# Expert routing: tokens turned by plain transposes, their variance from VectorE's statistics instruction, centring done on the pooled inputs

## The chip, the core and the metric

The program runs on one core of a Trainium2 chip. The metric is the time of one execution in device microseconds (us), from the first to the last of the core's work; lower is better. The engines are TensorE (PE for its products, PEld for its weight loads), VectorE (DVE), ScalarE (ACT), GpSimd (POOL) and SyncE (SP, which issues transfers). They run side by side and wait for each other on semaphores.

## The reference, cut to what matters

Three layers follow each other on `x` of 32 batches, 128 channels and 1024 tokens: a convolution-like recurrent layer, an attention layer, and a layer of 64 experts. The change is in the third, where each expert picks the 8 tokens of a batch for which its gate is highest (E = 64, K = 8):

```python
t = t + _L1_ffn_ref(_ln_t(t), gate_w, gate_b, weight1, weight2)   # _ln_t: over channels, eps 1e-5

def _L1_ffn_ref(x, gate_w, gate_b, weight1, weight2):
    logits = jnp.einsum('bsd,ed->bse', x, gate_w) + gate_b
    probs = jax.nn.softmax(logits, axis=1)
    vals, idx = jax.lax.top_k(probs.transpose(0, 2, 1), K)
    ...
    pooled = jnp.einsum('bked,bke->bed', gathered, topv)      # gathered: the chosen tokens of x
    h = jnp.concatenate([pooled.transpose(1, 0, 2), ones], axis=-1)
    h = jax.nn.gelu(jnp.einsum('ebd,edh->ebh', h, weight1), approximate=False)
    ...
```

The input of the experts is layer-normalised over the 128 channels: mean taken away, divided by the root of the variance plus 1e-5.

## The kernel before, in words

`build` calls the stages one after the other: `load_and_norm`, `rnn_layer`, `build_mask`, `attention`, `route`, `experts`, `combine`. Each stage is a block of its own: the next one starts when all engines have ended the last. The change touches `route` alone. All of `route` is unrolled: each engine has its own list of instructions, written out by hand, and starts them strictly in that order.

`route` goes over the 32 batches in 16 pairs. A pair `j` passes three iterations: `it = j`, `j + 1` and `j + 2`, so that in a middle iteration three pairs are worked on. `x_sb` holds the tokens with channels on the partitions; a batch is 8 slices of 128 tokens.

- In iteration `it` the two batches of pair `it` are turned (`pe_t1`, 4 products to a PSUM tile `ps_rt0` or `ps_rt1`): the slice is the stationary operand, the moving one is `centre` = identity minus 1/128, so the product turns the slice and takes the channel mean away. ScalarE copies each PSUM tile to `raw` (`act_raw`, 4 copies a pair), and squares a batch of it into `sq` (`act_sq`). VectorE sums the squares (`dve_var`: `ss`, then `ve` = sum/128 + 1e-5), GpSimd raises `ve` to the power -0.5 (`rs`). `pe_t1` of a batch waits until ScalarE has copied the tile of the batch before. TensorE also makes the gate logits of the pair (`pe_logits`, 16 products of 64 columns with `gate_c`, the centred gate).
- In iteration `it + 1` VectorE scales the logits by `rs` (`dve_scale`, tile `lt`), TensorE turns them (`pe_turn`), ScalarE adds the bias (`act_lg`), VectorE finds the eight largest (`MAX8`) and marks them (`MATCH_REPLACE8`), ScalarE takes the exponentials (`act_exp`), VectorE keeps the marked ones, and ScalarE divides by the sum (`act_weights`: `wn`). GpSimd stores `wn` to HBM for the last stage.
- In iteration `it + 2` TensorE turns `wn` in two halves (`pe_t3`, halves 0 and 1, both into the one tile `ps_rv`); VectorE multiplies each half by `rs` out of that tile (`dve_wnt`, `wn_t`). So half 1 cannot be turned before VectorE has done half 0. Then `pe_pool` sums `raw` with the weights `wn_t` into `ps_rw` (16 products), and ScalarE copies the sum to `pooled`.

The order in one iteration: TensorE does `pe_t1` for both batches of pair `it`, `pe_t3` half 0 of pair `it - 2`, `pe_turn` of `it - 1`, `pe_t3` half 1, `pe_logits` of `it`, `pe_pool` of `it - 2`. VectorE does `dve_scale` of `it - 1`, `dve_var` of the first batch, `dve_wnt` half 0, `dve_var` of the second batch, `dve_wnt` half 1, then the eight largest and the weights of `it - 1`. ScalarE does the copies and squares of `it`, then logits, exponentials and weights of `it - 1`, then `pooled` of `it - 2`.

Of the kernel before, what the change touches and what calls it, by code (L numbers as in the profile page):

```python
# [24 lines left out]
ACT = mybir.ActivationFunctionType  # L25
AX_X = mybir.AxisListType.X

B, C, L = 32, 128, 1024
# [5 lines left out]
E, H, TOPK = 64, 512, 8  # L34
KE = H // 128
Q = 128
NQ = L // Q
# [1170 lines left out]
def route(nc, d, x_sb, pooled):  # L1208

    NP = B // 2  # L1210
    GONE = -3.0e38
    with ExitStack() as ctx:
        st = Store(nc, ctx)
        ident = st.sb("ident_r", [128, 128])
        mean_w = st.sb("mean_r", [C, C])
        centre = st.sb("centre", [C, C])
# [2 lines left out]
        gate_b = st.sb("gate_b", [2 * E, 1])  # L1219
        half_neg = st.sb("half_neg_r", [Q, NQ])  # L1220
        ve = st.sb("ve", [Q, NQ])
        ss = st.sb("ss", [Q, NQ])
        rs = [st.sb(f"rs{p}", [Q, NQ, 2]) for p in range(3)]
        raw = [st.sb(f"raw{p}", [Q, NQ, C]) for p in range(6)]
        sq = st.sb("sq", [Q, NQ, C])
        lt = st.sb("lt", [Q, NQ, 2 * E])
        lg = st.sb("lg", [2 * E, L])
        ex = st.sb("ex", [2 * E, L])
# [5 lines left out]
        ps_t = [st.ps(f"ps_rt{i}", [128, 512]) for i in range(2)]  # L1234
# [3 lines left out]
        ps_w = st.ps("ps_rw", [128, 512])  # L1238
# [5 lines left out]
        gate_ready = st.sem("gate_ready")  # L1244
        t1_done = st.sem("t1_done")
        raw_ready = st.sem("raw_ready")
        sq_ready = st.sem("sq_ready")
        ss_ready = st.sem("ss_ready")
        ve_ready = st.sem("ve_ready")
        rs_ready = st.sem("rs_ready")  # L1250
        half_ready = st.sem("half_ready")
# [12 lines left out]
        t3_done = st.sem("t3_done")  # L1264
        wnt_ready = st.sem("wnt_ready")
        pool_done = st.sem("pooled_done")
        pooled_read = st.sem("pooled_read")

        def factor(j, h):
# [7 lines left out]
        with nc.Block() as block:  # L1277
            @block.sync
            def _(sp):
                for dst, name in ((ident, "c_ident"), (mean_w, "c_mean"), (gate_w, "L1_ffn_gate_w"),  # L1280
                                  (gate_b, "L1_ffn_gate_b")):
                    sp.dma_start(dst[:], d[name]).then_inc(loaded, 16)


            def pe_t1(pe, b):

                for h in range(2):
                    if b:
                        pe.wait_ge(raw_ready, 2 * b - 1 + h)
                    for i in range(4):  # L1290
                        j = 4 * h + i
                        last = nc.tensor.matmul(ps_t[h][:, i * C:(i + 1) * C], x_sb[:, b, j * Q:(j + 1) * Q],
                                                centre[:], start=(i == 0), stop=True, skip_group_check=True)
                    last.then_inc(t1_done, 1)

            def pe_logits(pe, j):

                if j:
                    pe.wait_ge(lt_ready, 2 * j)
                for h in range(2):  # L1300
                    for i in range(4):
                        k = 4 * h + i
                        for q in range(2):
                            at = i * 2 * E + q * E
                            last = nc.tensor.matmul(ps_l[h][:, at:at + E], x_sb[:, 2 * j + q, k * Q:(k + 1) * Q],
                                                    gate_c[:], start=(i == 0 and q == 0), stop=True,
                                                    skip_group_check=True)
                    last.then_inc(lgt_done, 1)

            def pe_turn(pe, j):  # L1310

                for h in range(2):
                    pe.wait_ge(lt_ready, 2 * j + 1 + h)
                    if j:
                        pe.wait_ge(lg_ready, 2 * j - 1 + h)
                    for i in range(4):
                        last = nc.tensor.transpose(ps_u[h][:, i * Q:(i + 1) * Q], lt[:, 4 * h + i, :], ident[:])
                    last.then_inc(tr_done, 1)

            def pe_t3(pe, j, h):  # L1320

                if h == 0:
                    pe.wait_ge(wn_ready, j + 1)
                if h or j:
                    pe.wait_ge(wnt_ready, 2 * j + h)
                for i in range(4):
                    k = 4 * h + i
                    last = nc.tensor.transpose(ps_v[:, i * Q:(i + 1) * Q], wn[j % 2][:, k * Q:(k + 1) * Q], ident[:])
                last.then_inc(t3_done, 1)

            def pe_pool(pe, j):

                pe.wait_ge(wnt_ready, 2 * j + 2)
                if j:
                    pe.wait_ge(pooled_read, j)
                for q in range(2):
                    for k in range(NQ):
                        last = nc.tensor.matmul(ps_w[:, q * E:(q + 1) * E], raw[(2 * j + q) % 6][:, k, :],
                                                wn_t[:, k, q * E:(q + 1) * E], start=(k == 0 and q == 0),
                                                stop=(k == NQ - 1), skip_group_check=True)  # L1340
                last.then_inc(pool_done, 1)

            @block.tensor
            def _(pe):
                pe.wait_ge(loaded, 64)
                pe.wait_ge(centre_ready, 1)
                nc.tensor.matmul(ps_w[:, 0:E], centre[:], gate_w[:]).then_inc(gate_done, 1)
                pe.wait_ge(gate_ready, 1)
                for it in range(NP + 2):
                    if it < NP:  # L1350
                        pe_t1(pe, 2 * it)
                        pe_t1(pe, 2 * it + 1)
                    if it >= 2:
                        pe_t3(pe, it - 2, 0)
                    if 1 <= it <= NP:
                        pe_turn(pe, it - 1)
                    if it >= 2:
                        pe_t3(pe, it - 2, 1)
                    if it < NP:
                        pe_logits(pe, it)  # L1360
                    if it >= 2:
                        pe_pool(pe, it - 2)


            def dve_var(dve, b):
                dve.wait_ge(sq_ready, b + 1)
                if b:
                    dve.wait_ge(ve_ready, b)
                nc.vector.tensor_reduce(ss[:], sq[:], AX_X, ALU.add).then_inc(ss_ready, 1)
                dve.wait_ge(ss_ready, b + 1)  # L1370
                if b:
                    dve.wait_ge(rs_ready, b)
                nc.vector.tensor_scalar(ve[:], ss[:], 1.0 / C, 1e-5, ALU.mult, ALU.add).then_inc(ve_ready, 1)

            def dve_scale(dve, j):
                dve.wait_ge(rs_ready, 2 * j + 2)
# [53 lines left out]
            def act_raw(act, b):  # L1430
                for h in range(2):
                    act.wait_ge(t1_done, 2 * b + 1 + h)
                    if h == 0 and b >= 6:
                        act.wait_ge(pool_done, b // 2 - 2)
                    nc.scalar.copy(raw[b % 6][:, 4 * h:4 * h + 4, :], ps_t[h][:].rearrange("t (i c) -> t i c", c=C)
                                   ).then_inc(raw_ready, 1)

            def act_sq(act, b):
                act.wait_ge(raw_ready, 2 * b + 2)
                if b:  # L1440
                    act.wait_ge(ss_ready, b)
                nc.scalar.activation(sq[:], raw[b % 6][:], ACT.Square).then_inc(sq_ready, 1)

            def act_lg(act, j):
                for h in range(2):
                    act.wait_ge(tr_done, 2 * j + 1 + h)
                    if h == 0 and j:
                        act.wait_ge(gone_ready, j)
                    nc.scalar.activation(lg[:, h * 512:(h + 1) * 512], ps_u[h][:], ACT_ID, bias=gate_b[:, 0:1]
                                         ).then_inc(lg_ready, 1)  # L1450
# [10 lines left out]
            def act_weights(act, j):  # L1461
# [4 lines left out]
                    act.wait_ge(t3_done, 2 * j - 2)  # L1466
                nc.scalar.mul(wn[j % 2][:], wt[:], sml[:, 2:3]).then_inc(wn_ready, 1)

            def act_pooled(act, j):
                act.wait_ge(pool_done, j + 1)  # L1470
                nc.scalar.copy(pooled[:, :, 2 * j:2 * j + 2].rearrange("c e b -> c b e"),
                               ps_w[:, 0:2 * E].rearrange("c (b e) -> c b e", e=E)).then_inc(pooled_read, 1)

            @block.scalar
            def _(act):
                act.wait_ge(loaded, 64)
                for it in range(NP + 2):
                    for q in range(2):
                        if it < NP:
                            act_raw(act, 2 * it + q)  # L1480
                            act_sq(act, 2 * it + q)
                    if 1 <= it <= NP:
                        act_lg(act, it - 1)
                        act_exp(act, it - 1)
                        act_weights(act, it - 1)
                    if it >= 2:
                        act_pooled(act, it - 2)


            @block.gpsimd  # L1490
# [326 lines left out]
```

## Time and profile before

| what | us |
|---|---|
| median of 3 runs | 3007.92 (3005.14 to 3011.26) |
| the profiled execution, its time | 3010.03 |
| its span, first to last instruction | 3007.3 |
| `route`, iterations 0 to 2 | 35.99 |
| `route`, iterations 3 to 14 | 160.95 |
| `route`, from iteration 15 to its last copy | 32.85 |

The span is cut at the starts of `pe_t1` in iterations 0, 3 and 15. `route` is thus 229.8 of the 3007.3 us. Over the whole span TensorE is busy 93%, ScalarE 68%, VectorE 58%. These shares mix stages with different limits; what the change is worth is read inside `route`. In the rows below, the busy time of an instruction overlaps its successor's a little on each engine, so the distance from start to start is the better measure of a stream.

### The profile page before, as it was taken

To read this page: it belongs to the slowest core of one execution; us is meant where nothing else is said; L and a number is where in the kernel's file an instruction comes from. 1 tells how busy PE (TensorE), PEld (TensorE's weight loads), DVE (VectorE), ACT (ScalarE), POOL (GpSimd) and SP (SyncE) were. 2 spreads that over 40 slices of the span, in tenths; PEclk is the share of its full clock that TensorE was granted. 3 is DMA by queue.
4 is the path that set the end of the run, shared out by engine and by line. 5 is a ranking of instruction groups with operands and counts; after the bars stand their busy time and mean duration, and the time that the engine had idled before them with its cause. 6 is when DMAs were issued, how large, how long until landed. Compare 5 with 4: busy or idle time off the path is not lost. (4 is left out here: it accounts for less than half of the span.)

```text
span 3007.3 us, 152845 instructions
## 1 busy us (share of the span) xinstructions
PE 2788.6 (93%) x64703; PEld 2524.1 (84%) x64703; DVE 1736.9 (58%) x9555; ACT 2053.2 (68%) x6698; POOL 719.7 (24%) x1225
## 2 busy tenths in 40 slices
PE   0699999999999999999999999995999999899775
PEld 0699999999999999999999999994888888899331
DVE  6555555555555555555555555545777778566115
ACT  4477777777777777777777777763888888566100
POOL 0122222222222222222222222222111111232000
PEclk9999999999999999999999999997999999999558
DMA  6000000000000000000000000001111110001768
GB/s 251 3 4 5 5 5 5 5 5 5 5 5 5 5 5 5 5 5 5 5 5 5 5 5 5 5 4 44 36 36 36 36 36 16 31 36 43 254 234 333
DMA packets 64107, 116.04 MB, mean 39 GB/s; under 512 B 24480, under 2 KB 30176, under 8 KB 63296
## 3 DMA queue, kind: packets, MB, share of 16 engines
q1 hardware_dynamic: 50800, 86.80, 8.1%
q10 hardware_dynamic: 10320, 11.09, 1.2%
q8 instruction: 508, 8.32, 1.2%
q0 software_dynamic: 2304, 8.39, 0.7%
q14 instruction: 175, 1.43, 0.2%
HBM read 79.51 MB, written 26.35 MB: 35 GB/s over the span
## 5 line engine op out<-in xcount | busy, mean ns | idle before, releaser
L574 DVE CUSTOM_DVE_ANT_1 h_parts<-ps_ta,h_parts 128x64 f16<-128x64 f32 x1024 | 230.0, 225 | 659.7 <-ACT ps_ta L494 658.6
L492 ACT ACTIVATE h_parts<-ps_ha,z_undo 128x64 f16<-128x64 f32 x1024 | 318.3, 311 | 319.6 <-PE ps_ha L414 282.9
L414 PE MATMUL ps_ha<-h_parts,w_hi 128*128 128x32 f16 x8192 | 519.5, 177 | 0.1
L414 PE MATMUL ps_ha<-h_parts,w_lo 128*128 128x32 f16 x8192 | 514.8, 176 | 0.0
L414 PE MATMUL ps_hb<-h_parts,w_lo 128*128 128x32 f16 x8192 | 514.8, 176 | 0.0
L414 PE MATMUL ps_hb<-h_parts,w_hi 128*128 128x32 f16 x8192 | 514.5, 176 | 0.0
L414 PEld LDWEIGHTS ps_ha<-h_parts,w_hi 128*128 128x128 f16 x8192 | 395.1, 96 | 62.4 <-issue 52.3
L414 PE MATMUL ps_ha<-h_parts,w_hi_s 128*128 128x32 f16 x8192 | 368.9, 176 | 0.5 <-DVE none L574 0.5
L414 PE MATMUL ps_hb<-h_parts,w_hi_s 128*128 128x32 f16 x8192 | 359.6, 176 | 0.0
L414 PEld LDWEIGHTS ps_hb<-h_parts,w_hi 128*128 128x128 f16 x8192 | 349.8, 96 | 0.0
L414 PEld LDWEIGHTS ps_ha<-h_parts,w_lo 128*128 128x128 f16 x8192 | 349.7, 96 | 0.0
L414 PEld LDWEIGHTS ps_hb<-h_parts,w_lo 128*128 128x128 f16 x8192 | 349.6, 96 | 0.0
L574 DVE CUSTOM_DVE_ANT_1 h_parts<-ps_tb,h_parts 128x64 f16<-128x64 f32 x1024 | 230.0, 225 | 181.5 <-ACT ps_tb L494 180.6
L492 ACT ACTIVATE h_parts<-ps_hb,z_undo 128x64 f16<-128x64 f32 x1024 | 322.1, 315 | 0.0
L611 POOL TENSOR_TENSOR ln_t<-sm 32x8 f32<-32x8 f32 x128 | 25.3, 197 | 1148.8 <-DMA sm<-rows 1148.8
L494 ACT ACTIVATE ps_tb<-ps_hb,z_undo 128x64 f32<-128x64 f32 x1024 | 295.8, 289 | 0.0
L414 PEld LDWEIGHTS ps_ha<-h_parts,w_hi_s 128*128 128x128 f16 x8192 | 284.6, 96 | 2.1 <-DVE none L574 0.8
L494 ACT ACTIVATE ps_ta<-ps_ha,z_undo 128x64 f32<-128x64 f32 x1024 | 285.5, 279 | 0.0
L414 PEld LDWEIGHTS ps_hb<-h_parts,w_hi_s 128*128 128x128 f16 x8192 | 277.2, 96 | 0.0
L620 POOL TENSOR_TENSOR ln_t<-ln_t,half_neg 32x8 f32<-32x8 f32 x128 | 209.5, 1636 | 180.3 <-DVE ln_t L548 180.3
L563 DVE SCALAR_TENSOR_TENSOR mem<-memp 32x1 f32<-32x1 f32 x1024 | 207.2, 202 | 5.4
L378 PE MATMUL ps_ha<-inp_lo,i_hi 128*128 128x128 f16 x1024 | 185.4, 219 | 0.0
(275 smaller groups left out, 7869.2 us busy)
## 6 DMA issues: line engine op xcount, KB each, us to landing
w<-in_w SPq DMA_DIRECT2D x32, 1024.0 KB
x_sb<-in_x SPq DMA_DIRECT2D x8, 2048.0 KB, 22.9
r_b<-s_ln SPq DMA_DIRECT2D x32, 512.0 KB, 3.5
out_y<-x_sb SPq DMA_DIRECT2D x32, 512.0 KB, 6.3
s_wn<-wn POOLq DMA_DIRECT2D x16, 512.0 KB, 3.0
wn_c<-s_wn ACTq DMA_DIRECT2D x16, 512.0 KB, 4.8
sm<-rows SPq DMA_DIRECT2D x384, 1.0 KB, 2.0
w_stage<-in_L_conv_w_hh SPq DMA_DIRECT2D x1, 1024.0 KB, 5.2
```

The source lines that it names most:

```text
L378: last = nc.tensor.matmul(ps_h[half][odd][:, p, m % 2], w[:, k, m * 128:(m + 1) * 128], steps, start=False, stop=False, skip_group_check=True)
L414: ins = nc.tensor.matmul(ps_h[half][i][:, p, m % 2, s // 2, :], w[:, k, m * 128:(m + 1) * 128], hx[q][:, k, r, :], start=False, stop=last, ...
L492: nc.scalar.activation(h_hi[p][:, 2 * half:2 * half + 2, s, :], z, ACT.Tanh, scale=z_undo[:, 0:1]).then_inc(hi_ready[half], 1)
L494: nc.scalar.activation(h[half][:], z, ACT.Tanh, scale=z_undo[:, 0:1]).then_inc(h_ready[half], 1)
L563: nc.vector.scalar_tensor_tensor(mem[:], memp[:, s:s + 1], 1.0, memp[:, s:s + 1], ALU.is_lt, ALU.mult).then_inc(mem_ready, 1)
L574: nc.vector.tensor_tensor_reduce(h_lo[p][:, 2 * half:2 * half + 2, s, :], h[half][:], h_hi[p][:, 2 * half:2 * half + 2, s, :], H_SCALE, -3 ...
L611: ch.step(nc.gpsimd.tensor_tensor(ln_t[:, 0, :], mean, mean, ALU.mult))
L620: ch.step(nc.gpsimd.tensor_tensor(r, ln_t[:, 2, :], half_neg[:], ALU.pow))
```

## The change

`pe_t1` becomes a plain transpose (identity as the moving operand), so `raw` holds tokens that are not centred. The variance no longer comes from squares: ScalarE's `act_sq` and VectorE's reduce go, and for each batch VectorE issues 8 `bn_stats` (one per slice of 128 tokens, over 128 channels) and 8 `bn_aggr`, then `ve`. Taking the mean away moves behind the pooling: ScalarE copies the pooled sum to `pw`, TensorE multiplies it by `centre` (`pe_centre`), and ScalarE copies that to `pooled`. The copy to `pw` is the last work of ScalarE in an iteration; `pe_centre` of pair `it - 3` stands behind `pe_t1` in the next, and one more iteration is added at the end.

```diff
             def pe_t1(pe, b):
...
-                        last = nc.tensor.matmul(ps_t[h][:, i * C:(i + 1) * C], x_sb[:, b, j * Q:(j + 1) * Q],
-                                                centre[:], start=(i == 0), stop=True, skip_group_check=True)
+                        last = nc.tensor.transpose(ps_t[h][:, i * C:(i + 1) * C], x_sb[:, b, j * Q:(j + 1) * Q],
+                                                   ident[:])
...
+            def pe_centre(pe, j):
+                pe.wait_ge(pw_ready, j + 1)
+                nc.tensor.matmul(ps_w[:, 2 * E:4 * E], centre[:], pw[:]).then_inc(centred, 1)
...
-                for it in range(NP + 2):
+                for it in range(NP + 3):
...
             def dve_var(dve, b):
-                dve.wait_ge(sq_ready, b + 1)
+                dve.wait_ge(raw_ready, 2 * b + 2)
+                if b:
+                    dve.wait_ge(mv_ready, NQ * b)
+                for k in range(NQ):
+                    nc.vector.bn_stats(stats[:, k, :], raw[b % 6][:, k, :]).then_inc(stats_ready, 1)
+                dve.wait_ge(stats_ready, NQ * (b + 1))
                 if b:
                     dve.wait_ge(ve_ready, b)
-                nc.vector.tensor_reduce(ss[:], sq[:], AX_X, ALU.add).then_inc(ss_ready, 1)
-                dve.wait_ge(ss_ready, b + 1)
+                for k in range(NQ):
+                    nc.vector.bn_aggr(mv[:, k, :], stats[:, k:k + 1, :]).then_inc(mv_ready, 1)
+                dve.wait_ge(mv_ready, NQ * (b + 1))
...
-                nc.vector.tensor_scalar(ve[:], ss[:], 1.0 / C, 1e-5, ALU.mult, ALU.add).then_inc(ve_ready, 1)
+                nc.vector.tensor_scalar(ve[:], mv[:, :, 1], 1e-5, None, ALU.add).then_inc(ve_ready, 1)
...
-            def act_sq(act, b):
...
+            def act_pw(act, j):
+                act.wait_ge(pool_done, j + 1)
+                if j:
+                    act.wait_ge(centred, j)
+                nc.scalar.copy(pw[:], ps_w[:, 0:2 * E]).then_inc(pw_ready, 1)
+
             def act_pooled(act, j):
-                act.wait_ge(pool_done, j + 1)
+                act.wait_ge(centred, j + 1)
```

On TensorE, in a middle iteration from `pe_turn` on, there stands before:

```order
L1317 MATMUL ps_ru<-ident_r,lt 128x128 x8
L1328 MATMUL ps_rv<-ident_r,wn 128x128 x4
L1305 MATMUL ps_rl<-gate_c,x_sb 128x64 x16
L1338 MATMUL ps_rw<-wn_t,raw 128x64 x16
L1292 MATMUL ps_rt<-centre,x_sb 128x128 x16
```

and in the changed kernel:

```order
L1320 MATMUL ps_ru<-ident_r,lt 128x128 x8
L1331 MATMUL ps_rv<-ident_r,wn 128x128 x4
L1308 MATMUL ps_rl<-gate_c,x_sb 128x64 x16
L1341 MATMUL ps_rw<-wn_t,raw 128x64 x16
L1295 MATMUL ps_rt<-ident_r,x_sb 128x128 x16
L1348 MATMUL ps_rw<-pw,centre 128x128
```

The 16 products that turn the tokens stay where they were, with another moving operand, and the centring product (stationary `centre`) follows them.

On VectorE, from the weights of one iteration to the first half of `wn_t` in the next, there stands before:

```order
L1398 SCALAR_TENSOR_TENSOR wt<-wt,ex 128x1024
L1381 TENSOR_TENSOR lt<-ps_rl0,rs2 128x512
L1381 TENSOR_TENSOR lt<-ps_rl1,rs2 128x512
L1369 TENSOR_REDUCE ss<-sq 128x8
L1373 TENSOR_SCALAR ve<-ss 128x8
L1405 TENSOR_TENSOR wn_t<-ps_rv,rs1 128x512
```

and in the changed kernel:

```order
L1413 SCALAR_TENSOR_TENSOR wt<-wt,ex 128x1024
L1396 TENSOR_TENSOR lt<-ps_rl0,rs2 128x512
L1396 TENSOR_TENSOR lt<-ps_rl1,rs2 128x512
L1379 BN_STATS stats_r<-raw0 128x6 x8
L1384 BN_AGGR mv_r<-stats_r 128x2 x8
L1388 TENSOR_SCALAR ve<-mv_r 128x8
L1420 TENSOR_TENSOR wn_t<-ps_rv,rs1 128x512
```

One reduce ahead of `wn_t` becomes sixteen small instructions; the same happens ahead of the second half.

On ScalarE, from the weights of one iteration to the first logits of the next, there stands before:

```order
L1467 ACTIVATE wn1<-wt,sml 128x1024
L1471 COPY pooled<-ps_rw 128x2x64
L1435 COPY raw0<-ps_rt0 128x512
L1435 COPY raw0<-ps_rt1 128x512
L1442 ACTIVATE sq<-raw0 128x1024
L1435 COPY raw1<-ps_rt0 128x512
L1435 COPY raw1<-ps_rt1 128x512
L1442 ACTIVATE sq<-raw1 128x1024
L1449 ACTIVATE lg<-ps_ru0,gate_b 128x512
```

and in the changed kernel:

```order
L1476 ACTIVATE wn1<-wt,sml 128x1024
L1482 COPY pw<-ps_rw 128x128
L1450 COPY raw0<-ps_rt0 128x512
L1450 COPY raw0<-ps_rt1 128x512
L1450 COPY raw1<-ps_rt0 128x512
L1450 COPY raw1<-ps_rt1 128x512
L1486 COPY pooled<-ps_rw 128x2x64
L1458 ACTIVATE lg<-ps_ru0,gate_b 128x512
```

The two squares are gone, `pw` takes the place of `pooled` behind the weights, and `pooled` stands behind the four copies.

## Rows read from the trace of the kernel before

**Rows 1.** Busy time by stretch of `route`: start:end, length, then each engine's busy us.

```profile
2564.97:2600.96 35.99, 32.71 (x248) 32.52 (x249) 20.78 (x30) 20.37 (x30) 11.11 (x8) 0.85 0.04 15
2600.96:2761.91 160.95, 152.79 (x1346) 149.96 (x1346) 106.58 (x156) 100.52 (x156) 46.41 (x36) 1.00 0.10 40
2761.91:2794.76 32.85, 28.90 (x202) 27.09 (x201) 15.35 (x22) 13.25 (x22) 5.02 (x5) 0.79 0.12 49
```

**Rows 2.** Timeline of TensorE, one middle iteration: start, length, engine, line, operation.

```profile
2681.44 3.84 PE L1292 MATMUL ps_rt<-centre,x_sb 128*128 128x128 f32 x32
2685.11 0.60 PE L1328 MATMUL ps_rv<-ident_r,wn 128*128 128x128 f32 x4
2685.55 1.04 PE L1317 MATMUL ps_ru<-ident_r,lt 128*128 128x128 f32 x8
2687.26 0.66 PE L1328 MATMUL ps_rv<-ident_r,wn 128*128 128x128 f32 x4 [0.68 <-DVE wn_t L1405]
2687.76 3.68 PE L1305 MATMUL ps_rl<-gate_c,x_sb 128*128 128x64 f32 x32
2691.28 3.74 PE L1338 MATMUL ps_rw<-wn_t,raw 128*128 128x64 f32 x32
2694.85 1.33 PE L1292 MATMUL ps_rt<-centre,x_sb 128*128 128x128 f32 x10
```

**Rows 3.** Timeline of ScalarE, the same iteration.

```profile
2681.64 0.38 ACT L1471 COPY pooled<-ps_rw 128x128 f32<-128x128 f32 x1 [0.22 <-PE ps_rw L1338]
2682.58 0.59 ACT L1435 COPY raw<-ps_rt 128x512 f32<-128x512 f32 x1 [0.56 <-PE ps_rt L1292]
2683.48 0.59 ACT L1435 COPY raw<-ps_rt 128x512 f32<-128x512 f32 x1 [0.31 <-PE ps_rt L1292]
2684.09 1.06 ACT L1442 ACTIVATE sq<-raw 128x1024 f32<-128x1024 f32 x1
2685.06 1.05 ACT L1435 COPY raw<-ps_rt 128x512 f32<-128x512 f32 x2
...
2693.68 1.15 ACT L1467 ACTIVATE wn<-wt,sml 128x1024 f32<-128x1024 f32 x1 [1.43 <-issue]
```

**Rows 4.** Timeline of VectorE: second variance of the stage, then the same middle iteration.

```profile
2574.16 0.17 DVE L1373 TENSOR_SCALAR ve<-ss 128x8 f32<-128x8 f32 x1
...
2685.18 1.22 DVE L1369 TENSOR_REDUCE ss<-sq 128x8 f32<-128x1024 f32 x1 [3.80 <-ACT sq L1442]
2686.44 0.17 DVE L1373 TENSOR_SCALAR ve<-ss 128x8 f32<-128x8 f32 x1
2686.52 0.69 DVE L1405 TENSOR_TENSOR wn_t<-ps_rv,rs 128x512 f32<-128x512 f32 x1
...
2689.52 1.22 DVE L1387 MAX8 top<-lg 128x8 f32<-128x1024 f32 x1
```

**Rows 5.** Timeline of VectorE in earlier stages: the nearest instructions to those added.

```profile
46.38 4.85 DVE L158 BATCH_NORM_STATS2 stats<-x_sb 128x6 f32<-128x512 f32 x8 [0.23 <-DMA x_sb<-in_x]
51.27 2.45 DVE L163 BATCH_NORM_AGGREGATE mv<-stats 128x2 f32<-128x12 f32 x32
...
2059.10 0.28 DVE L901 TENSOR_TENSOR mask<-tri,local_bias 128x128 f32<-128x128 f32 x1
2059.30 0.28 DVE L902 TENSOR_TENSOR mask<-tri,local_bias 128x128 f32<-128x128 f32 x1
```

**Rows 6.** Timeline of TensorE at the end of `route`.

```profile
2778.24 4.71 PE L1338 MATMUL ps_rw<-wn_t,raw 128*128 128x64 f32 x32 [0.78 <-DVE wn_t L1405]
...
2787.26 7.09 PE L1338 MATMUL ps_rw<-wn_t,raw 128*128 128x64 f32 x32 [0.78 <-DVE wn_t L1405]
```

**Rows 7.** Busy time by stretch there; behind POOL stands the granted clock.

```profile
2777.50:2780.80 3.30, 2.56 (x23) 2.56 (x23) 3.11 (x4) 1.67 (x4) 0.00 (x0) 1.00 0.18 70
2781.00:2794.70 13.70, 11.27 (x50) 10.10 (x49) 2.56 (x4) 1.73 (x3) 0.53 (x1) 0.50 0.10 38
```

**Rows 8.** Timeline of SyncE: the first transfer of the stage behind `route`.

```profile
2795.01 0.33 SPq L1553 DMA_DIRECT2D ident_e<-in_c_ident  x1
```

More of the change, by code:

```diff
@@ L1221, in route @@
         ve = st.sb("ve", [Q, NQ])
-        ss = st.sb("ss", [Q, NQ])
+        stats = st.sb("stats_r", [Q, NQ, 6])
+        mv = st.sb("mv_r", [Q, NQ, 2])
         rs = [st.sb(f"rs{p}", [Q, NQ, 2]) for p in range(3)]
         raw = [st.sb(f"raw{p}", [Q, NQ, C]) for p in range(6)]
-        sq = st.sb("sq", [Q, NQ, C])
+        pw = st.sb("pw", [C, 2 * E])
         lt = st.sb("lt", [Q, NQ, 2 * E])
@@ L1246, in route @@
         raw_ready = st.sem("raw_ready")
-        sq_ready = st.sem("sq_ready")
-        ss_ready = st.sem("ss_ready")
+        stats_ready = st.sem("stats_ready")
+        mv_ready = st.sem("mv_ready")
+        pw_ready = st.sem("pw_ready")
         ve_ready = st.sem("ve_ready")
@@ L1266, in route @@
         pool_done = st.sem("pooled_done")
+        centred = st.sem("pooled_centred")
         pooled_read = st.sem("pooled_read")
@@ L1352, in _ @@
                         pe_t1(pe, 2 * it + 1)
-                    if it >= 2:
+                    if it >= 3:
+                        pe_centre(pe, it - 3)
+                    if 2 <= it < NP + 2:
                         pe_t3(pe, it - 2, 0)
@@ L1356, in _ @@
                         pe_turn(pe, it - 1)
-                    if it >= 2:
+                    if 2 <= it < NP + 2:
                         pe_t3(pe, it - 2, 1)
@@ L1360, in _ @@
                         pe_logits(pe, it)
-                    if it >= 2:
+                    if 2 <= it < NP + 2:
                         pe_pool(pe, it - 2)
             def dve_var(dve, b):
-                dve.wait_ge(sq_ready, b + 1)
+                dve.wait_ge(raw_ready, 2 * b + 2)
[4 more added lines that the diff above has]
+                dve.wait_ge(stats_ready, NQ * (b + 1))
                 if b:
                     dve.wait_ge(ve_ready, b)
-                nc.vector.tensor_reduce(ss[:], sq[:], AX_X, ALU.add).then_inc(ss_ready, 1)
-                dve.wait_ge(ss_ready, b + 1)
+                for k in range(NQ):
+                    nc.vector.bn_aggr(mv[:, k, :], stats[:, k:k + 1, :]).then_inc(mv_ready, 1)
+                dve.wait_ge(mv_ready, NQ * (b + 1))
                 if b:
                     dve.wait_ge(rs_ready, b)
-                nc.vector.tensor_scalar(ve[:], ss[:], 1.0 / C, 1e-5, ALU.mult, ALU.add).then_inc(ve_ready, 1)
+                nc.vector.tensor_scalar(ve[:], mv[:, :, 1], 1e-5, None, ALU.add).then_inc(ve_ready, 1)
             def dve_scale(dve, j):
@@ L1436, in act_raw @@
                                    ).then_inc(raw_ready, 1)
-            def act_sq(act, b):
[L1439 to L1442, printed above, removed]
             def act_lg(act, j):
@@ L1467, in act_weights @@
                 nc.scalar.mul(wn[j % 2][:], wt[:], sml[:, 2:3]).then_inc(wn_ready, 1)
+            def act_pw(act, j):
[3 more added lines that the diff above has]
+                nc.scalar.copy(pw[:], ps_w[:, 0:2 * E]).then_inc(pw_ready, 1)
             def act_pooled(act, j):
-                act.wait_ge(pool_done, j + 1)
+                act.wait_ge(centred, j + 1)
                 nc.scalar.copy(pooled[:, :, 2 * j:2 * j + 2].rearrange("c e b -> c b e"),
-                               ps_w[:, 0:2 * E].rearrange("c (b e) -> c b e", e=E)).then_inc(pooled_read, 1)
+                               ps_w[:, 2 * E:4 * E].rearrange("c (b e) -> c b e", e=E)).then_inc(pooled_read, 1)
             @block.scalar
@@ L1476, in _ @@
                 act.wait_ge(loaded, 64)
-                for it in range(NP + 2):
+                for it in range(NP + 3):
                     for q in range(2):
@@ L1480, in _ @@
                             act_raw(act, 2 * it + q)
-                            act_sq(act, 2 * it + q)
+                    if it >= 3:
+                        act_pooled(act, it - 3)
                     if 1 <= it <= NP:
@@ L1485, in _ @@
                         act_weights(act, it - 1)
-                    if it >= 2:
-                        act_pooled(act, it - 2)
+                    if 2 <= it < NP + 2:
+                        act_pw(act, it - 2)
             @block.gpsimd
```

## The prediction

> **What bounds the kernel now.** First the busy times by stretch: they cut `route` into a fill of three iterations, twelve even iterations of 160.95 / 12 = 13.41 us, and an end [rows 1]. In the even part TensorE is busy 152.79 of 160.95 us, VectorE 106.58, ScalarE 100.52. TensorE is thus the first suspect, but 0.68 us of every iteration it waits. The TensorE timeline [rows 2] shows where: it turns the tokens (2681.44 to 2685.11, 3.67 us), half 0 of `wn`, the logits' turn, then waits until 2687.26 for VectorE's `wn_t` before half 1, then logits (3.52) and pooling (3.57). The other two timelines, read backwards from that wait, give the loop: `wn_t` starts at 2686.52 right behind the first variance [rows 4]; the reduce at 2685.18 waited for the square, which stands behind two copies [rows 3]; the second copy started 2.04 us after the iteration. So the 13.41 us are: 2.04 to the second copy, 0.59 for it, square, reduce and `ve` to 2686.52, `wn_t` 0.69, 0.05 to TensorE, half 1 0.50, logits 3.52, pooling 3.57. A saving on TensorE ahead of the wait counts only if VectorE comes earlier as well. The stage behind begins its transfers 0.3 us after `route` ends [rows 1, 8], so what `route` gains or loses the end of the program should feel in full.
>
> **Turning.** The program has 16 products where the trace shows 32 records of 0.115 us, and as many records as products (4, 8, 4) where identity is the moving operand, 0.11 us each [rows 2]. A plain transpose so costs one record instead of two: 16 x 0.11 = 1.76 us for a pair instead of 3.67. The copies now set the pace instead: the second batch's turn needs the copied tiles of the first.
>
> **Variance on VectorE.** Today 1.34 us a batch from the reduce's start to `wn_t` [rows 4]. No row has a `bn_stats` of 128 columns. One of 512 takes about 4.85 / 8 = 0.60 from start to start; a plain 128-column instruction takes 0.20 (2059.10 to 2059.30) with 0.28 busy [rows 5]. The two lie on one line (0.40 for 384 columns more), so I take 0.20. The aggregate takes 2.45 / 32 = 0.077 over 12 inputs; I take that for 6. A batch: 8 x 0.20 = 1.60, 0.08 until the last is out, 0.04 to the next (as between reduce and `ve`), 8 x 0.077 = 0.62, 0.08 + 0.04, and 0.08 from `ve` to the next: 2.54 us, 1.20 more. Bounds: a quarter of the 512-column time (0.15) and a little less for the aggregate give about 2.0; no overlap at all (0.28, and 0.16 for the aggregate) gives 3.7.
>
> **ScalarE.** Two squares go (2 x 1.06), a copy `pw` comes (0.38, as `pooled` today). The squares stood between copies and reduce, so this time goes from the path of the wait; `pw` stands behind `wn` and ahead of the next copies, and so joins a path.
>
> **Centring.** Two records of 0.115 = 0.23 us a pair on TensorE, ahead of the wait for `wn_t`, which hides it. Without that cover it would cost 12 x 0.23 = 2.8 us. No transfer moves; GpSimd's power follows `ve` as before.
>
> **The sum.** Two loops now compete.
>
> Loop A, through TensorE. First copy 0.66 after the iteration's start: four transposes take 0.60 [rows 2], and 0.06 to ScalarE (today the eighth record ends at about 2681.44 + 7 x 0.115 + 0.27 = 2682.52, and the copy starts at 2682.58 [rows 3]); second copy 0.46 later (two copies take 1.05, one 0.59), 1.13 with rounding; its 0.59; 0.04; variance 2.54; `wn_t` 0.69; 0.05; half 1 0.50; logits 3.52; pooling 3.57. Together 12.63.
>
> Loop B, through VectorE and ScalarE. From `MAX8` (2689.52) to `wn` (2693.68) 4.16; `wn` to the next ScalarE instruction 1.06 (1.15 less the 0.09 overlap seen between square and copy, 2684.09 + 1.06 against 2685.06); `pw` 0.29; first copy 0.46; second 0.59; 0.04; variance 2.54; `wn_t` 0.60 to the next; variance 2.54; `wn_t` 0.60; `MAX8` again. Together 12.88. It is slack today, as the reduces are shorter; the change makes it the longer loop.
>
> So an iteration takes 12.88 instead of 13.41: 12 x 0.53 = 6.4 us. Fill: three times 0.53 = 1.6, and about 1.0 more, since the second variance of the stage (2574.16 today, 9.19 us after the start [rows 1, 4]) no longer waits for squares (two copies, and two variances of 2.54, end about 7.6 after the start), of which I count two thirds as kept; ends 0 and 4.5. End: `pe_centre` stands ahead of half 0 and waits for `pw`, which waits behind `wn`. In each of the last two iterations that is some 0.7 us (0.29, the product 0.23 or twice that at the lower clock, hand-overs), and the last pair adds `pw`, product and hand-overs, 1.0: 2.4 us lost. Sum: -6.4 - 2.6 + 2.4 = -6.6 us. The profiled execution, 3010.03 (span 3007.3 and 2.7 around it), would become 3003.4; it lies 2.1 above the median, so I forecast a median of 3007.92 - 6.6 = 3001.3.
>
> **Rival 1: the clock of TensorE falls now and then.** With copies starting at r, half 1 waits until r + 0.46 + 0.59 + 0.04 + 2.54 + 0.69 + 0.05 = r + 4.37. TensorE is done with turning at r + 1.58, centring r + 1.81, half 0 r + 2.25, logits' turn r + 3.29: a wait of 1.08 us instead of 0.68. A wait of 0.68 left the granted clock at 1.00 in all twelve even iterations [rows 1]. At the end a wait of 0.78, followed directly by 64-column products, was followed by the fall from 1.00 (2.4 GHz) to 0.50 (1.2 GHz) at about 2780.9, in those products, and it stayed there [rows 6, 7]. Mine has transposes behind it, but is longer. The price: 32 pooling records take 7.09 at the lower clock against 3.74 [rows 2, 6]; a fall in the late logits costs 1.3 + 3.35, and 0.4 in the next turning, about 5 us. One fall gives 3006, two 3011.
>
> **Rival 2, slower: it falls in most iterations.** The same place and price; it decides from three falls on (-6.6 + 15 = +8), and in all twelve gives -6.6 + 60, a median of 3061. Against it: today 2.65 us of each iteration (2685.11 to 2687.76) hold transposes and a wait alone, at clock 1.00 [rows 1, 2]. The Trainium skill (TensorE: Matmul & The Clock Gate, Part 4: PE-mode transpose) says that a product in transpose mode does not count as busy time for the full clock the way others do; by that rule the turning would count as rest and this rival would be the likeliest. The trace leans against it, in the stretch just named.
>
> **Rival 3, slower: small statistics instructions do not overlap.** Variance 3.7: loop B becomes 15.2, 12 x 1.8 + 5 + 2.4 = +29, 3037. Against: every short VectorE pair in [rows 5] overlaps.
>
> **Rival 4: the plain transpose of this operand still takes two records.** Second copy at 2.04, loop A 13.54: +4, 3012. Against: [rows 2], on three sites.
>
> **Rival 5: cheaper statistics.** Variance 2.0 to 2.3: loop A, 12.1 to 12.4, decides; 2990 to 2996.
>
> **How the numbers follow.** Forecast 0.52, rival 1 0.21, rival 2 0.10, rival 3 0.05, rival 4 0.02, rival 5 0.10. About 0.2% (6 us) is what a measurement of this kernel can tell from no change. The forecast's -6.6 has about 4 us around it (variance and fill), so two thirds of it, 0.35, lie beyond 6 us: with rival 5, faster 0.45. Same: the rest, 0.17, most of rival 1, 0.17, and rival 4, 0.02: 0.36. Slower: rivals 2 and 3, and what is left of rival 1: 0.19. The range takes in rival 5's upper half and up to three falls: 2994 to 3016.
>
> **What would show it.** Turning: 16 records at 0.11 us. Eight statistics in about 1.7 us, eight aggregates in about 0.7. The wait of half 1 near 1.1 us, iterations 12.9 us apart, ScalarE's `pw` directly behind `wn` with no wait. Granted clock 1.00 through the even part; any 0.50 there is rival 1 or 2. Wrong would be a variance far from 2.5 us, or a loop that I do not have.

## The result, and the profile after

The changed kernel takes 2999.81 us (median of 8 runs, 2997.28 to 3001.71), against 3006.11 for the kernel before (median of 8 runs, 3000.86 to 3011.36): a ratio of 0.9978, 95% interval 0.9968 to 0.9988. That is 6.3 us less where 6.6 were forecast. The near match of the total is luck: it hides two misses of opposite sign, and the rows show both.

First the stretches of `route`, cut as in [rows 1], and 200 us of what follows it: start:end, length, busy us of TensorE, its weight loads, VectorE, ScalarE, GpSimd, granted clock, DMA share, GB/s.

```profile
2563.00:2595.74 32.74, 26.78 (x200) 25.46 (x201) 26.38 (x120) 13.96 (x24) 10.78 (x7) 0.83 0.04 17
2595.74:2746.52 150.78, 135.69 (x1179) 129.19 (x1178) 130.95 (x517) 76.07 (x145) 46.73 (x36) 1.00 0.11 43
2746.52:2781.41 34.89, 29.54 (x194) 27.01 (x193) 17.97 (x53) 12.55 (x25) 5.02 (x5) 0.77 0.11 46
2781.41:2981.41 200.00, 148.76 (x1070) 55.91 (x1072) 48.63 (x85) 10.84 (x17) 4.62 (x16) 0.62 0.80 280
```

Against [rows 1] the fill lost 3.25 us, the twelve even iterations 10.17, and the end grew by 2.04: `route` is 11.4 us shorter (218.4 instead of 229.8). But the span fell only from 3007.3 to 2999.4. `route` began 1.97 us earlier (2563.00 against 2564.97; this is not the change's, as in the profiles of all kernels here, changed or not, it begins between 2563.0 and 2565.0). From its last copy to the end of the span the program takes 217.98 us, where it took 212.58: 1.97 + 11.38 - 5.40 = 7.95. So in these two executions nearly half of what `route` gained is gone behind it, in stages that the change does not touch.

Now one even iteration of the changed kernel, all engines in order of time (start, length, engine, line, operation, number of records, and the idle time ahead with what ended it). It answers to [rows 2 to 4].

```profile
2657.87 1.15 ACT L1476 ACTIVATE wn<-wt,sml 128x1024 f32<-128x1024 f32 x1 [1.43 <-issue]
...
2658.41 1.04 PE L1295 MATMUL ps_rt<-ident_r,x_sb 128*128 128x128 f32 x8
2658.93 0.24 ACT L1482 COPY pw<-ps_rw 128x128 f32<-128x128 f32 x1
2659.08 1.07 ACT L1450 COPY raw<-ps_rt 128x512 f32<-128x512 f32 x2
...
2659.72 1.14 PE L1295 MATMUL ps_rt<-ident_r,x_sb 128*128 128x128 f32 x8 [0.26 <-ACT raw L1450]
2660.18 1.64 DVE L1379 BATCH_NORM_STATS2 stats_r<-raw 128x6 f32<-128x128 f32 x8 [1.19 <-ACT raw L1450]
...
2660.70 0.39 PE L1348 MATMUL ps_rw<-pw,centre 128*128 128x128 f32 x2
...
2661.86 0.64 DVE L1384 BATCH_NORM_AGGREGATE mv_r<-stats_r 128x2 f32<-128x6 f32 x8
...
2662.61 0.69 DVE L1420 TENSOR_TENSOR wn_t<-ps_rv,rs 128x512 f32<-128x512 f32 x1
...
2663.22 1.63 DVE L1379 BATCH_NORM_STATS2 stats_r<-raw 128x6 f32<-128x128 f32 x8
2663.36 0.66 PE L1331 MATMUL ps_rv<-ident_r,wn 128*128 128x128 f32 x4 [0.97 <-DVE wn_t L1420]
...
2665.65 0.68 DVE L1420 TENSOR_TENSOR wn_t<-ps_rv,rs 128x512 f32<-128x512 f32 x1
...
2666.25 1.22 DVE L1402 MAX8 top<-lg 128x8 f32<-128x1024 f32 x1
...
2667.37 3.74 PE L1341 MATMUL ps_rw<-wn_t,raw 128*128 128x64 f32 x32
...
2670.41 1.15 ACT L1476 ACTIVATE wn<-wt,sml 128x1024 f32<-128x1024 f32 x1 [1.43 <-issue]
2670.95 0.72 PE L1295 MATMUL ps_rt<-ident_r,x_sb 128*128 128x128 f32 x5
```

The pair of batches is turned by 16 records in two bursts, where it took 32. Between the bursts TensorE waits 0.26 us for the copies, as the prediction said that the copies would set the pace. The variance takes 2.43 us (2660.18 to 2662.61), and `wn_t` releases half 1 of `wn`'s turn after a wait of 0.97. From one turning to the next it is 12.54 us (2658.41 to 2670.95). `pw` stands directly behind `wn` and takes 0.15 us from its start to that of the next copy.

Loop B, read off these rows: `MAX8` to `wn` 4.16, `wn` to `pw` 1.06 (2657.87 to 2658.93), `pw` 0.15, two copies 1.10 (2659.08 to 2660.18), then 2.43 + 0.61 + 2.43 + 0.60 to the next `MAX8`: 12.54. Loop A, with 2.43 for the variance in place of 2.54, is 12.63 - 0.11 = 12.52. The two now have the same length. That reading is what the experiments put to the test first.

### The profile page after: what moved, and what is told of

It reads as the page before. It is cut to its first block and busy times, and to the rows that moved or that the text cites. A ratio compares the mean times of both kernels' runs of the same rounds, so it can differ in the third digit from the quotient of the medians.

```text
span 2999.4 us, 152876 instructions
## 1 busy us (share of the span) xinstructions
PE 2771.2 (92%) x64479; PEld 2496.3 (83%) x64479; DVE 1768.4 (59%) x10035; ACT 2021.6 (67%) x6682; POOL 719.2 (24%) x1225
```

## Experiments

The table holds all kernels that ran: the ratio to the kernel before with its interval, and, of the profiled execution, the length of an even iteration, `route` (first product to last `pooled` copy), the time from there to the end of the span, and the granted clock in the first 200 us of that. Each ratio is to executions of the kernel before that ran beside that kernel; their median lies between 3006 and 3009, so a ratio does not follow from the medians of the table alone. The profiled columns come from one execution each. In the edits below, `...` stands for lines left out, and conditions on `it` are shortened or left out.

| kernel | median us | ratio [interval] | iteration | route | behind | clock behind |
|---|---|---|---|---|---|---|
| before | 3006.11 | 1 | 13.41 | 229.8 | 212.6 | 0.67 |
| changed | 2999.81 | 0.9978 [0.9968, 0.9988] | 12.53 | 218.4 | 218.0 | 0.62 |
| two records | 3015.23 | 1.0030 [1.0018, 1.0042] | 13.43 | 231.6 | 219.4 | 0.61 |
| squares kept | 2998.24 | 0.9972 [0.9962, 0.9983] | 12.51 | 215.9 | 216.8 | 0.60 |
| statistics only | 3009.76 | 1.0012 [1.0002, 1.0023] | 13.43 | 230.4 | 211.4 | 0.66 |
| statistics twice | 3095.0 | 1.0299 [1.0272, 1.0325] | 15.6 or 20 to 22 | 308.7 | 223.0 | 0.60 |
| `pw` behind the copies | 3000.14 | 0.9979 [0.9969, 0.9990] | 12.52 | 216.8 | 217.3 | 0.60 |
| half of the logits early | 3001.73 | 0.9973 [0.9963, 0.9982] | 12.53 | 218.4 | 217.5 | 0.63 |
| both | 2999.25 | 0.9967 [0.9955, 0.9979] | 12.37 | 216.1 | 217.5 | 0.64 |
| first batch early | 2983.61 | 0.9916 [0.9903, 0.9929] | 11.25 | 203.1 | 221.8 | 0.63 |
| pause of two copies | 3002.51 | 0.9988 [0.9977, 0.9998] | 12.53 | 219.1 | 219.6 | 0.59 |
| pause of five copies | 3005.12 | 0.9997 [0.9988, 1.0006] | 12.53 | 222.4 | 217.0 | 0.63 |
| before with pause | 3012.45 | 1.0016 [1.0006, 1.0027] | 13.41 | 234.2 | 216.8 | 0.60 |
| no centring | 3005.32 | 0.9990 [0.9978, 1.0002] | 12.52 or 18.4 | 228.4 | 210.7 | 0.69 |

### Which part brings the gain

**Two records.** The changed kernel with the ordinary product in place of the transpose, identity as the moving operand.

```diff
-  last = nc.tensor.transpose(ps_t[h][:, i * C:(i + 1) * C], x_sb[:, b, j * Q:(j + 1) * Q], ident[:])
+  last = nc.tensor.matmul(ps_t[h][:, i * C:(i + 1) * C], x_sb[:, b, j * Q:(j + 1) * Q], ident[:],
+                          start=(i == 0), stop=True, skip_group_check=True)
```

> The changed kernel, but the tokens are turned by an ordinary product with the identity instead of a transpose; nothing else differs. Theory (an even iteration lasts as long as the longer of two loops, A through TensorE's second half of wn, B through VectorE and ScalarE; the transpose shortens A): 32 records again, second copy at about 2.04 us, loop A 2.04 + 0.59 + 0.04 + 2.43 + 0.69 + 0.05 + 0.50 + 3.52 + 3.57 = 13.43, so iterations 13.4 us apart and about 10 us more than the changed kernel, 3008 to 3012. Rival (the gain came from the squares and reduces that are gone): iterations stay at 12.55 us, time stays near 3000.

Measured: 3015.23 us and iterations of 13.43. TensorE's timeline:

```profile
2667.39 3.84 PE L1295 MATMUL ps_rt<-ident_r,x_sb 128*128 128x128 f32 x32
...
2673.23 0.66 PE L1331 MATMUL ps_rv<-ident_r,wn 128*128 128x128 f32 x4 [0.47 <-DVE wn_t L1420]
```

There are 32 records again, and the same shape of operands, so the two records belong to the form of the instruction and not to `centre`. With the gain of the turning gone, nothing of the change is left but its costs: the time rises above the kernel before, and above the 3008 to 3012 that were expected. In the profile `route` has 1.8 us of that (231.6 against 229.8) and the stages behind it 6.8 (219.4 against 212.6).

**Squares kept.** The changed turning and centring, but the variance by ScalarE's square and VectorE's reduce. The mean's square is not subtracted there.

```diff
-  nc.vector.bn_stats(stats[:, k, :], raw[b % 6][:, k, :]).then_inc(stats_ready, 1)
...
-  nc.vector.bn_aggr(mv[:, k, :], stats[:, k:k + 1, :]).then_inc(mv_ready, 1)
+  nc.vector.tensor_reduce(ss[:], sq[:], AX_X, ALU.add).then_inc(ss_ready, 1)
...
+  act_sq(act, 2 * it + q)
```

> The changed kernel, but the variance comes from ScalarE's squares and VectorE's reduce as before; as raw is not centred there, the square of the mean is not taken away from it (that part of the computation is left out, its time is a few cycles on VectorE). Theory of the two loops: A = 1.13 + 0.59 + 0.02 + 1.06 + 0.03 + 1.34 + 0.69 + 0.05 + 0.50 + 3.52 + 3.57 = 12.50, B about 11.9, so iterations near 12.5 us as with the statistics instruction, time within 2 us of the changed kernel (2998 to 3002). Rival (the statistics instruction brings the gain): iterations back to 13.4 us, 3008 or more.

Measured: iterations of 12.51, `route` 215.9, 2998.24 us. The statistics instruction brings nothing in the even part: where it stands for 12.53, the squares stand for 12.51. This tells where the time went, and not that squares would do in a complete kernel at 12.51: the mean left out here is a sum over each token's 128 channels, which on VectorE would be one more reduce a batch of about the 1.22 us in [rows 4] (an estimate), not a few cycles. How much of that would show, no run tells; the statistics instruction gives mean and variance together.

**Statistics only.** The kernel before with `bn_stats` and `bn_aggr` in place of square and reduce; turning and centring as before.

> The kernel before, with the variance from the statistics instructions alone; tokens still turned and centred by two-record products, no centring behind the pooling. Theory of the two loops: A = 2.04 + 0.59 + 0.04 + 2.43 + 0.69 + 0.05 + 0.50 + 3.52 + 3.57 = 13.43, B about 12.7, so iterations of 13.4 us, as before; time within 3 us of the kernel before. Rival (the statistics instruction brings the gain): iterations near 12.6 us, 10 us less than before.

Measured: iterations of 13.43 (before 13.41), 3009.76 us. Alone the statistics cost nothing much and gain nothing. The three runs together give the gain of the even part to the plain transpose: with it and squares the iteration is 12.51, with statistics and no transpose 13.43.

**Statistics twice.** The changed kernel with each `bn_stats` issued a second time into a tile that nobody reads.

```diff
...
+  for k in range(NQ):
+      nc.vector.bn_stats(spare[:, k, :], raw[b % 6][:, k, :]).then_inc(spare_ready, 1)
   for k in range(NQ):
       nc.vector.bn_stats(stats[:, k, :], raw[b % 6][:, k, :]).then_inc(stats_ready, 1)
```

> The changed kernel with each bn_stats issued twice, once into a tile that nobody reads. Each variance grows by 8 x 0.2 = 1.6 us. Theory with TensorE's clock unchanged: loop A 14.1, loop B 12.55 + 3.2 = 15.7 decides, so iterations 3.2 us longer and about 45 us more in all, 3045; the wait ahead of the second half of wn grows from 0.97 to about 2.5 us. Rival (a wait of that length lets TensorE's clock fall to the lower level in most iterations): granted clock well below 1.00 in the even part, pooling 7.1 instead of 3.7 us, of the 5 us price some 1.5 us hidden by loop B's slack, so up to 3090.

Measured: 3095.0 us (two executions), a little above the 3090 that the rival allowed. Of thirteen iterations six take 15.6 us, which is loop B with twice the statistics, and seven take 19.9 to 21.8. Three in a row, from one half 1 of `wn`'s turn to the next, by stretch:

```profile
2612.19:2633.93 21.74, 19.23 (x98) 18.63 (x98) 14.00 (x60) 6.74 (x12) 3.89 (x4) 0.61 0.06 24
2633.93:2653.97 20.04, 17.62 (x98) 17.02 (x98) 14.01 (x60) 6.65 (x12) 3.89 (x4) 0.66 0.07 27
2653.97:2669.61 15.64, 11.52 (x99) 10.84 (x99) 14.02 (x60) 6.35 (x12) 3.90 (x4) 1.00 0.09 36
```

The wait ahead of half 1 is 2.52, 2.51 and 2.43 us at the head of these three. In the first two the granted clock goes from 2.4 down to 1.2 GHz, and the products that follow the wait take the 4 to 6 us more; in the third it stays up. That is the prediction's rivals 1 and 2, at their place and near their price, with a wait 1.5 us longer than the change makes it.

### Do the two loops really have the same length?

**`pw` behind the copies** shortens loop B alone, by 0.15 us. The centring product moves with it, behind the turn of the logits, and the copy to `pooled` behind the bias.

```diff
-  if 2 <= it < NP + 2: act_pw(act, it - 2)
   for q in range(2): act_raw(act, 2 * it + q)
+  if it >= 3: act_pw(act, it - 3)
...
```

> The changed kernel with pw moved on ScalarE behind the four raw copies, and the centring product behind the logits' turn. Loop B loses the 0.15 us that pw takes ahead of the copies: 12.53 to 12.38. Theory (both loops are 12.53 long): loop A still decides, iterations stay at 12.53 us, the time within 1.5 us of the changed kernel's 2999.8 apart from what the stages behind route do. Rival (loop B alone decides): 12.38, 1.8 us less.

Measured: 12.52. Loop A holds it.

**Half of the logits early** takes the wait out of loop A alone.

```diff
   pe_turn(pe, it - 1)
+  pe_logits(pe, it, (0,))
   pe_t3(pe, it - 2, 1)
-  pe_logits(pe, it)
+  pe_logits(pe, it, (1,))
```

> The changed kernel with half 0 of the logits (1.76 us) moved on TensorE ahead of half 1 of wn's turn, into the 0.97 us wait. That takes the wait out of loop A; TensorE's own work would allow 11.3 to 11.6 us. Theory (both loops are 12.53 long): loop B holds the iteration at 12.53, and TensorE's wait turns up elsewhere, in the turning of the tokens. Rival (the path through TensorE alone decides): 11.6 us, 11 us less in the even part.

Measured: 12.53. TensorE's timeline shows where its wait went:

```profile
2660.66 1.15 PE L1295 MATMUL ps_rt<-ident_r,x_sb 128*128 128x128 f32 x8 [1.19 <-ACT raw L1452]
...
2663.17 1.90 PE L1308 MATMUL ps_rl<-gate_c,x_sb 128*128 128x64 f32 x16
2664.91 0.61 PE L1331 MATMUL ps_rv<-ident_r,wn 128*128 128x128 f32 x4
```

Half 1 no longer waits, and the second burst of the turning waits 1.19 us in place of 0.26: the 0.97 us moved there almost whole.

**Both.**

> The edits of the two runs before, together. Theory: loop A gone, loop B shorter by 0.15 us: 12.38 us per iteration, 1.8 us less in the even part than the changed kernel. Rival (something else holds both at 12.53): 12.53.

Measured: 12.37. Each edit alone gives nothing, and both together give just the 0.15 us by which loop B was shortened. So both loops stood at 12.53.

**First batch early.** On top of both, the first batch of the next pair is turned ahead of the pooling and copied ahead of `wn`.

```diff
   pe_logits(pe, it, (1,))
+  pe_t1(pe, 2 * it + 2)
   pe_pool(pe, it - 2)
...
   act_exp(act, it - 1)
+  act_raw(act, 2 * it + 2)
   act_weights(act, it - 1)
...
-  raw = [st.sb(f"raw{p}", [Q, NQ, C]) for p in range(6)]
+  raw = [st.sb(f"raw{p}", [Q, NQ, C]) for p in range(8)]
```

> On top of both edits the first batch of a pair is turned ahead of the pooling and copied ahead of wn, with eight raw buffers in place of six. That takes wn, pw and both first copies out of loop B: VectorE would start the statistics right behind lt. VectorE's chain: lt 1.19, two variances of 2.43, two wn_t of 0.60, MAX8 to lt 3.99, together 11.24 us; TensorE's work is 11.3 us (12.53 less its waits of 0.97 and 0.26). Theory: iterations of 11.3 to 11.6 us, about 11.5, 12 us less in the even part than the changed kernel, the time near 2988 (the stages behind route have moved by 6 us between kernels so far). Rival (a loop not seen, through the hand-over between ScalarE, TensorE and VectorE): 12.0 us or more.

Measured: 2983.61 us, iterations of mostly 11.25, `route` 203.1. This version is faster than both kernels: 21 to 29 us under the kernel before by its interval. VectorE's timeline:

```profile
2651.26 1.28 DVE L1400 TENSOR_TENSOR lt<-ps_rl,rs 128x512 f32<-128x512 f32 x2
2652.46 1.63 DVE L1383 BATCH_NORM_STATS2 stats_r<-raw 128x6 f32<-128x128 f32 x8
...
2655.49 1.64 DVE L1383 BATCH_NORM_STATS2 stats_r<-raw 128x6 f32<-128x128 f32 x8
...
2658.51 1.22 DVE L1406 MAX8 top<-lg 128x8 f32<-128x1024 f32 x1
...
2662.51 1.28 DVE L1400 TENSOR_TENSOR lt<-ps_rl,rs 128x512 f32<-128x512 f32 x2
```

The statistics follow `lt` directly, where VectorE sat idle for 1.19 us in the changed kernel. From `lt` to `lt` it is 11.25, the sum of VectorE's own work that the expectation gave as 11.24. VectorE's own chain bounds this version.

### What makes the stages behind `route` longer

**Pauses.** Copies that nobody reads, ahead of the last copy of `pooled`, so that only the moment of `route`'s end moves: two or five in the changed kernel, four in the kernel before.

```diff
...
+  for r in range(5):
+      if r: act.wait_ge(paused, r)
+      nc.scalar.copy(ex[:], lg[:]).then_inc(paused, 1)
   act_pooled(act, it - 3)
```

> The changed kernel with two copies of 1024 columns on ScalarE (about 1.15 us each, read by nobody) ahead of the last copy of pooled, some 0.9 us of them beside the centring product: route ends 1.4 us later, and nothing else differs. Asks why the stages behind route take 217.98 us in the changed kernel and 212.58 in the one before. Theory (their length hangs on the moment at which they start, through the stretches in which TensorE's granted clock is up, not on what the change does): it moves by several us in one of the three paused kernels, up or down, within the 211 to 223 seen so far. Rival (it hangs on what the changed kernel leaves behind): 217.5 within 1 us, the time 1.4 us above the changed kernel's.

> The same with five copies: route ends 4.8 us later. Theory (the moment decides): the stages behind may take anything from 211 to 223 us, other than with two copies. Rival (what the changed kernel leaves behind): 217.5 within 1 us, the time 4.8 us above the changed kernel's.

> The kernel before with four such copies between its last pooling and the last copy of pooled: route ends 4.6 us later. Theory (the moment decides): the stages behind route may leave the 211.4 to 212.6 us that they took in the two profiles with the old path so far, to 215 or more. Rival (what the changed kernel leaves behind makes them longer): 212 within 1 us, and the time 4.6 us above the kernel before.

Measured behind `route`: 219.6, 217.0 and 216.8 us. The first 200 us of it by stretch, in the profile of the kernel before and then of the kernel before with its pause:

```profile
2794.76:2994.76 200.00, 144.14 (x1080) 55.27 (x1080) 51.82 (x90) 10.84 (x18) 4.63 (x16) 0.67 0.82 288
```

```profile
2798.74:2998.74 200.00, 149.12 (x1068) 55.58 (x1070) 48.96 (x85) 10.86 (x17) 4.63 (x16) 0.60 0.82 285
```

With a pause and nothing else the clock behind falls from 0.67 to 0.60 and the stages take 4.2 us more: so far the moment decides. But the medians speak against it. The profiled execution of that kernel was the longest of its twelve, 3017.45 against a median of 3012.45, and by the ratio it stands 4.8 us above the kernel before, for a `route` that is 4.4 longer: nothing lost behind. The changed kernel with two and with five copies stands 3.6 and 0.9 us under it, for routes 10.7 and 7.4 shorter: 7 and 6.5 lost behind, whatever the moment. The pauses leave it open.

**No centring.** The changed kernel without `pw` and without its product, so that the mean stays in the pooled sums: this part of the computation is left out.

```diff
-  if it >= 3: pe_centre(pe, it - 3)
...
-  if 2 <= it < NP + 2: act_pw(act, it - 2)
...
-  act.wait_ge(centred, j + 1)
+  act.wait_ge(pool_done, j + 1)
```

> The changed kernel without the centring of the pooled inputs: neither pw nor its product; pooled is copied straight from the pooling's accumulator, so the mean stays in it (that part of the computation is left out). In route: iterations of 12.53 us (loop A), at the end about 2.4 us less, so route near 216 us. Asks what makes the stages behind route take some 5 us more in all kernels with the new path (medians less the profiled start and route: 215 to 217 us, against 210 to 214 in the three with the old one). Theory 1 (the centring's product and copy leave it behind, as the comparison of the two-record kernel with the statistics-only one suggests: 5.5 us more, of which only 1.1 in route): these stages fall back to about 212, the time to about 2992. Theory 2 (something else, or chance between kernels): they stay at 216 to 217, the time near 2997.

Measured: 3005.32 us, a time that neither theory gave. The stages behind did fall back, to 210.7 us, with the clock at 0.69, but `route` took 228.4 instead of 216. By stretch, an iteration of `route` that follows a wait of 1.20 us, the next one, and the 200 us behind `route`:

```profile
2602.29:2620.60 18.31, 17.40 (x97) 16.80 (x97) 10.92 (x44) 6.49 (x11) 3.90 (x4) 0.63 0.07 29
2620.60:2633.12 12.52, 11.08 (x97) 10.54 (x97) 10.92 (x44) 6.30 (x11) 3.90 (x4) 1.00 0.11 44
```

```profile
2791.74:2991.74 200.00, 139.97 (x1080) 53.25 (x1080) 54.06 (x93) 10.85 (x17) 4.67 (x16) 0.69 0.82 293
```

TensorE's timeline of the first of these iterations:

```profile
2602.29 0.66 PE L1328 MATMUL ps_rv<-ident_r,wn 128*128 128x128 f32 x4 [1.20 <-DVE wn_t L1411]
2602.78 5.44 PE L1305 MATMUL ps_rl<-gate_c,x_sb 128*128 128x64 f32 x32
2608.02 7.03 PE L1338 MATMUL ps_rw<-wn_t,raw 128*128 128x64 f32 x32
```

Without the centring product the wait ahead of half 1 grows from 0.97 to 1.20 us, and in two iterations (18.31 and 18.40 us) the clock falls behind it, at 5.8 us each. That is rival 1 as the prediction told it, at "about 5 us" a fall. Leaving out a product that was costed at nothing thus went with 11.7 us more in this execution. After eight more waits of 1.19 or 1.20, and one of 1.55, the clock held. The runs of this kernel lie between 2995 and 3012 us, wider than the changed kernel's. A number of falls that differs from one execution to the next would do that, but it is not shown: the kernel before, whose even part shows no fall, spreads as far, from 2999 to 3013.

What the fourteen profiles show together is the link of the last two columns of the table: three kernels have a granted clock of 0.66 to 0.69 behind `route` and take 210.7 to 212.6 us there, eleven have 0.59 to 0.64 and take 216.8 to 223.0. TensorE's busy time carries the difference. From `route`'s last copy to the end of the span, in the kernel before and then in the changed one (columns as above):

```profile
2794.76:3007.35 212.59, 147.85 (x1088) 56.30 (x1088) 56.44 (x97) 10.84 (x18) 4.63 (x16) 0.68 0.81 288
2781.41:2999.39 217.98, 155.10 (x1088) 57.82 (x1088) 56.65 (x97) 10.84 (x17) 4.62 (x16) 0.64 0.80 281
```

The same 1088 records are busy 7.25 us longer, and the time in which TensorE is not busy fell from 64.7 to 62.9. So the time given back is time at TensorE's lower clock. Which kernels get the higher one is not settled. The two-record kernel differs from "statistics only" just in where it centres, and loses 8.0 us against it (219.4 against 211.4) in the profile and 5.5 in the medians, of which `route` has 1.1; with no centring it is 210.7. That points to the centring. The paused kernel before, 216.8 without centring behind the pooling, points away from it, but that is its longest execution. An estimate by the medians is more even: a kernel's median, less the profiled time outside the span and the profiled end of `route`, leaves 208.7 to 212.7 us behind `route` for the three kernels with the old centring (the paused one 211.8) and 210.7 for the one with none, against 214.3 to 220.6 for the ten that centre behind the pooling. It takes each `route` from one profile, so it strengthens the hint and does not prove it, and no run shows how the centring would lower the clock behind `route`. The cause stays open.

## Why the prediction was right, and where it was not

- **What bounds the kernel.** Right: the wait for `wn_t` was read as the end of a chain through copies, square and reduce. In the two-record kernel the centring product fills part of that wait (0.47 us instead of 0.68) and the iteration stays at 13.43: less waiting brings nothing while `wn_t` comes no earlier, and with the transpose it does.
- **Turning.** Right: 16 records in place of 32.
- **Variance.** Mis-sized by a little: 2.43 us against 2.54, between the forecast and rival 5 (2.0 to 2.3). Eight statistics start within 1.68 us of the first until the aggregate (forecast 1.60 + 0.08 + 0.04 = 1.72), the aggregates take 0.67 (0.62 + 0.08 + 0.04 = 0.74).
- **`pw`.** Mis-sized: 0.15 us from start to start, where 0.29 was taken from a copy that writes with a stride (0.38 or 0.39 long, against 0.24 for `pw`).
- **The even part.** The two loops were right, and the size of loop B off by these two terms: 2 x 0.11 + 0.14 = 0.36 us per iteration, 12.88 - 0.36 = 12.52. Twelve of them, with one that took 12.89, gave -10.2 us, not -6.4. Loop A came out at its 12.63 - 0.11, so loop B is not "the longer loop" that the change was to make it, but as long as A.
- **Centring.** Right in the even part, where it was put at nothing: a steady iteration takes 12.53 us with it and 12.52 without it. What leaving it out did to the clock was not foreseen.
- **Fill and end.** -3.3 us for -2.6, and +2.0 for +2.4. The fill lies inside its bounds; the end had none.
- **The step that failed.** "What `route` gains or loses the end of the program should feel in full." It did not: 5.4 us of 11.4 went in the stages behind, at TensorE's lower clock. [Rows 1, 8] only showed that their first transfer follows `route`'s end in 0.3 us, not that their length is fixed. The total came out right by luck, because this miss and that of the even part nearly cancel.
- **Rivals.** Rivals 3 and 4 are gone: the small instructions overlap (0.20 us from start to start), and a transpose is one record. Rivals 1 and 2 did not happen in the changed kernel: the wait is 0.97 us (1.08 forecast) and the granted clock of the even part 1.00. They were real all the same: two falls at a wait of 1.20 with no centring product, seven at one near 2.5. The Trainium skill (TensorE: Matmul & The Clock Gate, Part 4: PE-mode transpose) says that a product in transpose mode does not count as busy in the same way. Read as rest, as rival 2 did, it would have let the clock fall in most iterations; the changed kernel speaks against that reading: between pooling and logits it has 5.4 us (2658.41 to 2663.85) of transposes and waits with one 0.39 us product in them, at 1.00. Whether that product kept the clock or the shorter wait did, the run without centring does not tell apart, since it changes both.

## What to carry to other kernels

When a change shortens a path, write down every loop through the stage with its length: here two stood within 0.01 us of each other, each edit to one alone gave nothing, and only moving work out of both (the first batch ahead of the pooling and of `wn`) gave some 16 us more. Taking a small product out from in front of a wait can cost more than it frees: here two falls of the clock, 11.7 us, came in one execution without it. And a stage behind the change is no constant if its clock goes up and down, so read the granted clock there before counting a gain in full.

## What was not expected of the hardware

- The granted clock behind `route` lies between 0.59 and 0.69 for the same instructions, and the 12 us between 210.7 and 223.0 follow it in the main, with work in the same order.
- A wait of 1.20 us ahead of the same instruction was followed by the lower clock in two iterations of one execution and not in the others; the kernel with half of the logits early waits 1.19 us in each iteration, between two bursts of transposes, and shows no iteration at the lower clock.
- In every kernel with the statistics instruction and a steady even part one iteration is 0.35 us longer (12.89 for 12.53 in the changed kernel), with a wait of VectorE that the profile puts to "issue". The kernel with the squares kept has none. It was not followed up.
